# The opening jobs of an attention block, moved to another PSUM bank and one sequence earlier inside the feed-forward ahead of it

**Profile.** How to read it: one execution, slowest core, us unless ns; L and a number is a source line. 1 busy time by engine, 2 the same in 40 slices (tenths; PEclk the granted TensorE clock), 3 DMA queues, 4 the chain that set the end, 5 groups by cost and what they waited for, 6 DMA issues and landing times. The chain is left out here.

```text
span 3482.6 us, 70085 instructions
## 1 busy us (share of the span) xinstructions
PE 3049.3 (88%) x23640; PEld 2358.0 (68%) x23640; DVE 2696.7 (77%) x6902; ACT 2123.2 (61%) x5264; POOL 1576.3 (45%) x1287
## 2 busy tenths in 40 slices
PE   5998999999985999997789989888988993899998
PEld 3666666666664888887456656666665662788888
DVE  4666666666666999995688888888888883899997
ACT  3777777777772344343677777777778782344443
POOL 4323223232203555554135666655556655455554
PEclk9999999999996999998899999999999996999999
DMA  5354353543423000000434444444454441111100
GB/s 91 53 77 66 56 77 57 74 68 53 72 36 120 13 19 13 19 19 17 63 55 74 67 75 73 61 74 67 67 74 69 72 84 51 37 37 37 32 24 25
DMA packets 133654, 193.45 MB, mean 56 GB/s; under 512 B 15110, under 2 KB 81030, under 8 KB 132614
## 3 DMA queue, kind: packets, MB, share of 16 engines
q1 hardware_dynamic: 133302, 188.96, 31.8%
HBM read 45.12 MB, written 28.84 MB: 21 GB/s over the span
## 5 line engine op out<-in xcount | busy, mean ns | idle before, releaser
L476 ACT ACTIVATE a_probs<-a_probs,a_negmax 128x176 f32<-128x176 f32 (+4 forms) x1024 | 502.7, 491 | 250.5 <-DVE a_negmax L402 246.5
L402 DVE CUSTOM_DVE_ANT_0 a_probs<-a_mask,a_score 128x176 f32<-128x176 f32 (+4 forms) x1024 | 404.3, 400 | 308.2 <-PE a_turned L560 149.8
L560 PE MATMUL a_turned<-ident,a_probs 128*128 128x128 f32 (+1 forms) x2176 | 403.3, 279 | 52.2 <-DVE a_pT L411 25.6
L1996 DVE CUSTOM_DVE_ANT_0 b_u<-b_u,b_score 128x512 f32<-128x512 f32 x512 | 341.0, 682 | 130.1 <-PE b_score L2235 126.7
L2109 ACT ACTIVATE b_u<-b_u,b_negmax 128x512 f32<-128x512 f32 x512 | 367.1, 718 | 106.8 <-DVE b_negmax L1996 105.6
L1493 PE MATMUL f_y_bank<-f_wdT,f_hqT 128*128 128x256 f32 x1536 | 362.8, 387 | 41.7 <-ACT f_hqT L1424 38.3
L1288 POOL TENSOR_TENSOR f_hq<-f_h_mark,f_nscale 128x704 f32<-128x704 f32 x128 | 177.6, 1387 | 407.4 <-DVE f_h_mark L1357 407.4
L1988 DVE SCALAR_TENSOR_TENSOR b_u<-b_u,b_score 128x1024 f32<-128x1024 f32 x256 | 310.4, 1217 | 65.9 <-ACT b_u L2102 60.9
L2102 ACT ACTIVATE b_u<-b_score 128x1024 f32<-128x1024 f32 x256 | 261.9, 1024 | 158.6 <-PE b_score L2225 157.0
L1493 PEld LDWEIGHTS f_y_bank<-f_wdT,f_hqT 128*128 128x128 f32 x1536 | 288.7, 192 | 91.4 <-issue 56.8
L336 POOL COPY a_rec<-a_inv_sums 128x512 f32<-128x512 f32 x32 | 19.5, 610 | 703.4 <-DVE a_inv_sums L416 703.4
(11 more groups left out here) (271 smaller groups left out, 7274.0 us busy)
## 6 DMA issues: line engine op xcount, KB each, us to landing
b_stack<-b_part SPq DMA_DIRECT2D x192, 256.0 KB, 7.8
a_stack_q<-a_part SPq DMA_DIRECT2D x192, 128.0 KB, 4.4
a_wide_k<-a_part SPq DMA_DIRECT2D x96, 164.0 KB, 7.8
a_stack_k<-a_part SPq DMA_DIRECT2D x96, 128.0 KB, 4.7
xs<-in_x_dram SPq DMA_DIRECT2D x16, 512.0 KB, 10.4
x_before_b<-xs SPq DMA_DIRECT2D x16, 512.0 KB, 2.9
b_units<-b_hi_lo SPq DMA_DIRECT2D x128, 64.0 KB
b_xres<-x_before_b SPq DMA_DIRECT2D x16, 512.0 KB, 3.8
```

Of the source, the lines that this page charges most:

```text
L402: dve.tensor_tensor_reduce(out=probs[:, n % 2, j, 0:keys(n)], in0=mask_of(n), in1=score[j][:, 0:keys(n)], scale=-1.0, scalar=3.0e38, op0=A ...
L476: act.activation(probs[:, n % 2, j, 0:keys(n)], probs[:, n % 2, j, 0:keys(n)], ACT.Exp, bias=negmax[:, n, j:j + 1], scale=-1.0, accum_out= ...
L560: m = nc.tensor.transpose(turned[j % 2][0:rows, u, :], chunk(n, probs[:, n % 2, j, :], u), ident[:])
L1996: dve.tensor_tensor_reduce(out=u[:, n, j, :], in0=u[:, n, j, :], in1=score[:, j, :], scale=-0.05, scalar=3.0e38, op0=ALU.add, op1=ALU.min, ...
```

**Starting point.**

| what | us |
|---|---|
| median of 3 runs | 3481.36 (3473.24 to 3483.72) |
| profiled execution, its time / its span | 3484.37 / 3482.6 |
| PE, DVE, ACT, POOL busy over the span | 3049.3, 2696.7, 2123.2, 1576.3 |
| window 1500 to 1532: PE / DVE busy, granted clock | 29.89 / 31.07, 1.00 |
| window 1532 to 1564: PE / DVE busy, granted clock | 30.01 / 30.22, 1.00 |
| VectorE from its subtraction of tile (13,2) to that of (13,3): start, next start | 1540.56, 1550.05 |
| window 1564 to 1596: PE / DVE busy, granted clock | 21.55 / 17.37, 0.84 |
| window 1634 to 1650: PE / POOL busy, granted clock | 9.71 / 13.08, 0.85 |
| start of the gate product of (14,1), (14,2), (14,3) | 1566.73, 1583.26, 1597.25 |
| start of the gate product of (15,0), (15,1), (15,2), (15,3) | 1606.96, 1615.82, 1623.13, 1630.12 |
| up / down product of (15,1) | 2.17 / 2.75 |
| up product of (15,3): start, length | 1632.80, 2.17 |
| last down product of this feed-forward: start, length | 1657.10, 2.83 |
| first product of attention b | 1663.83 |

**Reference program.**

```python
x = x + attn_a(_layernorm(x), Wq, Wk, Wv, Wo)          # 16 heads, sparse masks
x = x + ffn(_layernorm(x), w_gate, w_up, w_down)       # the block touched
x = x + attn_b(_layernorm(x), ...)                     # its opening is done in the block above
x = x + ffn(_layernorm(x), w_gate, w_up, w_down)

def ffn(x, w_gate, w_up, w_down):                      # inner width 704
    gate = fp4_linear(x, w_gate)
    y = fp4_linear(x, w_up)
    h = silu(gate) * y
    return fp4_linear(h, w_down)                       # both operands rounded in blocks of 16

def attn_b(x, ...):
    qq = Q @ Wc2q + bc2q;  kq = K @ Wc2q + bc2q        # 8 numbers a head
    qn, kn = norm(qq), norm(kq)
    fid = (qq @ kq.T) / maximum(qn * kn, 1e-8)
    ...
```

**Change tried.** The jobs write into the first of the two gate banks instead of xT_bank. xT0, xT1 and B0 move from (14,1), (14,2), (14,3) to (13,1), (13,2), (13,3), N0 from (15,0) to (14,0), G0 from (15,4) to (15,0). On TensorE each stands behind the up product of its tile and ahead of the down product, waits for that tile's silu (which has read the gate bank), and the gate product of the next tile waits until the job's result has been read. On the other engines the partners move with them: the reads on VectorE stand behind the tile's hidden work, those on ScalarE behind move_hidden; the statistics, the norm and the standardising stand one sequence earlier, the four quarters of the inverse norms and the spread in sequence 14, the high and the low part in (15,1).

```diff
@@ -1303,13 +1303,13 @@
                     if head and s in (4, 5):
                         m = 4 * (s - 4) + n
                         pool.memset(head.units[:, m // 4, 2 * (m % 4):2 * (m % 4) + 2, :], 0.0)
-                    if head and (s, n) == (SEQS - 3, 3):
+                    if head and (s, n) == (SEQS - 4, 3):
                         head.pool_norm(pool)
-                    if head and s == SEQS - 1 and n < 4:
+                    if head and s == SEQS - 2:
                         head.pool_inverse(pool, n)
-                    if head and (s, n) == (SEQS - 1, 3):
+                    if head and (s, n) == (SEQS - 2, 3):
                         head.pool_spread(pool)
-                    if head and (s, n) == (SEQS - 1, 5):
+                    if head and (s, n) == (SEQS - 1, 1):
                         head.pool_low(pool)
 
             front.pool_norm(pool, 1)
@@ -1367,14 +1367,14 @@
                 for n, t, behind in slots(s):
                     if n < TILES and has(s + (n + 1) // TILES):
                         front_low(s + (n + 1) // TILES if n == 3 else s, (n + 1) % TILES)
-                    if head and (s, n) == (SEQS - 2, 3):
-                        head.vector_base(dve, xT_bank[:])
-                    if head and (s, n) == (SEQS - 1, 0):
-                        head.vector_norms(dve, xT_bank[:])
-                    if head and (s, n) == (SEQS - 1, 5):
-                        head.vector_units(dve, xT_bank[:])
                     if t is not None:
                         hidden(s, t)
+                    if head and (s, n) == (SEQS - 3, 3):
+                        head.vector_base(dve, gate[:, 0, :])
+                    if head and (s, n) == (SEQS - 2, 0):
+                        head.vector_norms(dve, gate[:, 0, :])
+                    if head and (s, n) == (SEQS - 1, 0):
+                        head.vector_units(dve, gate[:, 0, :])
                     if behind(3):
                         residual(*behind(3))
                     if n == 0 and has(s + 2):
@@ -1385,7 +1385,7 @@
                         front.vector_scales(dve, s + 2)
                     if behind(1):
                         round_hidden(*behind(1))
-                    if head and (s, n) == (SEQS - 3, 2):
+                    if head and (s, n) == (SEQS - 4, 2):
                         dve.wait_ge(s_add, TILES)
                         head.vector_statistics(dve, front.x_of(0))
 
@@ -1429,21 +1429,21 @@
                         front_move(s + (n + 1) // TILES if n == 3 else s, (n + 1) % TILES)
                     if t is not None:
                         do_silu(s, t)
-                    if head and (s, n) in ((SEQS - 2, 1), (SEQS - 2, 2)):
-                        head.scalar_input(act, xT_bank[:], n - 1)
-                    if head and (s, n) == (SEQS - 2, 3):
-                        head.scalar_square(act)
-                    if head and (s, n) == (SEQS - 1, 5):
-                        head.scalar_high(act)
                     if behind(3):
                         move_hidden(*behind(3))
+                    if head and (s, n) in ((SEQS - 3, 1), (SEQS - 3, 2)):
+                        head.scalar_input(act, gate[:, 0, :], n - 1)
+                    if head and (s, n) == (SEQS - 2, 0):
+                        head.scalar_square(act)
+                    if head and (s, n) == (SEQS - 1, 1):
+                        head.scalar_high(act)
                     if n == 0 and has(s + 1):
                         front.scalar_magnitude(act, s + 1)
                     if n == 2 and has(s + 2):
                         front.scalar_standard(act, s + 2)
                     if behind(1):
                         magnitude(*behind(1))
-                    if head and (s, n) == (SEQS - 2, 0):
+                    if head and (s, n) == (SEQS - 3, 0):
                         head.scalar_standard(act, front.x_of(0))
 
             front_move(0, 0)
@@ -1493,44 +1493,42 @@
                     m = mm(y_bank[:, 0:H], hqT[:, t % 2, c * P:(c + 1) * P], wdT[:, c, :], start=c == 0, stop=c == IC - 1)
                 m.then_inc(s_y, 1)
 
-            EARLY = {(SEQS - 2, 1): "xT0", (SEQS - 2, 2): "xT1", (SEQS - 2, 3): "B0", (SEQS - 1, 0): "N0",
-                     (SEQS - 1, 4): "G0"} if head else {}
-
-            def early(s, n):
-
-                job = EARLY[s, n]
-                pe.wait_ge(s_xTm, min(2 + tile(s, n), TILES * SEQS))
+            EARLY = {(SEQS - 3, 1): "xT0", (SEQS - 3, 2): "xT1", (SEQS - 3, 3): "B0", (SEQS - 2, 0): "N0",
+                     (SEQS - 1, 0): "G0"} if head else {}
+            EARLY_BEFORE = {divmod(tile(*at) + 1, TILES): job for at, job in EARLY.items()}
+
+            def early(s, t):
+
+                job, side = EARLY[s, t], gate[:, 0, :]
+                pe.wait_ge(s_silu, tile(s, t) + 1)
                 if job[0] == "x":
                     pe.wait_ge(head.s_xh, TILES)
-                    head.turn_input(xT_bank, int(job[2]))
+                    head.turn_input(side, int(job[2]))
                 elif job == "B0":
                     head.freed(pe, "xT0")
                     head.freed(pe, "xT1")
-                    head.project(xT_bank[:])
+                    head.project(side)
                 elif job == "N0":
                     pe.wait_ge(head.s_sq, 1)
-                    head.square_sums(xT_bank)
+                    head.square_sums(side)
                 else:
-                    head.freed(pe, "N0")
                     pe.wait_ge(head.s_rn8, 1)
-                    head.turn_norms(xT_bank)
+                    head.turn_norms(side)
 
             def body(s):
                 for n, t, behind in slots(s):
+                    if (s, t) in EARLY_BEFORE:
+                        head.freed(pe, EARLY_BEFORE[s, t])
                     if t is not None:
                         expand(s, t, 0)
-                    if (s, n) in EARLY and n < TILES:
-                        early(s, n)
                     if behind(3):
                         turn_hidden(*behind(3))
                     if t is not None:
                         expand(s, t, 1)
+                    if (s, t) in EARLY:
+                        early(s, t)
                     if behind(3):
                         down(*behind(3))
-                    if (s, n) in EARLY and n >= TILES:
-                        early(s, n)
-                    elif (s, n) in EARLY:
-                        head.freed(pe, EARLY[s, n])
                     if n in (0, 1):
                         front_turn(s, n + 2)
                     if n in (2, 3) and has(s + 1):
```

**After the run.** Change in run time: -0.32%.

The changed kernel takes 3469.47 us (median of 17 runs, 3465.4 to 3476.14) against 3481.36 us before (17 runs, 3473.24 to 3486.83): ratio 0.9968, 95% interval 0.9960 to 0.9976, that is 11.1 us less by the ratio (8.4 to 13.9). The forecast was 3467 us.

A forecast was written before the change was run, and what follows sets the result against it. VectorE was taken to set the pace up to the last three sequences of the first feed-forward, TensorE from sequence 14 on. Terms 15.5 + 8.5 - 4.5 - 5 = 14.5 us gained gave 3467 us, range 3455 to 3479.

The forecast's parts named there:

- Sequence 14 without holes: Tiles (14,1) to (14,3): without early turns, 9.5 us then some 7.4 each, so (15,0) starts about 15.5 us sooner.
- The tail without the last job: End of the first feed-forward: loses GpSimd wait 4.19 us, turn 1.08 and slow down product 5.46; 8.5 us gained.
- The jobs moved into sequence 13: Sequence 13 and (14,0): two turns, projection, norm sums now stand there, with the moved standardising; about 4.5 us lost.
- The last job keeps its wait: Behind the up product of (15,0): 3.9 us idle, 0.66 turn, some 2 us slower products; 5 us lost.
- The rival: Gate bank holds TensorE 3 us at each of five tiles, each hole costing 2.5 us more: 3494 us; slower, chance 0.05.

**Why the prediction was right.**

The cause of the gain: the jobs no longer stand between a tile's gate product and its up product. Before, TensorE stood still 6.01 and 4.44 us there, until VectorE had read the transpose bank, and VectorE then stood still 5.98 and 5.01 us for the up product that came late. VectorE before:

```profile
1574.42 0.42 DVE L1324 TENSOR_TENSOR f_xqT<-f_xT_bank,f_xqT 128x256 fp32r<-128x256 f32 x1 [0.36 <-ACT f_xqT L1401]
1580.83 0.89 DVE L1334 TENSOR_TENSOR f_hid<-f_silu,f_up 128x704 f32<-128x704 f32 x1 [5.98 <-PE f_up L1476]
...
1594.82 0.89 DVE L1334 TENSOR_TENSOR f_hid<-f_silu,f_up 128x704 f32<-128x704 f32 x1 [5.01 <-PE f_up L1476]
```

With the jobs behind the up product, in a gate bank already read, the gate products of sequence 14 came 7.31 us apart in place of 16.53 and 13.99. I compare the block's last four sequences, from the start of the first gate product of sequence 12 to the end of the last down product, and call this the stretch. With only the new place, in the old sequences, it took 153.6 us against 164.6 before and 150.0 with the full change; with only the earlier sequence and the old place it took 165.8 us.

The prediction put both holes down to VectorE's pace. That holds for the second, where VectorE was busy up to its read. For the first it does not: VectorE ended the previous tile at 1569.34 us, and its read at 1574.42 came right behind ScalarE's move of the same input (L1401), which stood behind a wait for GpSimd and 2.06 us of standardising. ScalarE before:

```profile
1570.42 1.06 ACT L1010 ACTIVATE f_x_mag<-f_xu 128x1024 f32<-128x1024 f32 x1 [7.28 <-POOL f_xu L955]
...
1572.06 2.06 ACT L1078 ACTIVATE b_xh_xT<-xs,b_shift,b_rstd 128x256 f32<-128x256 f32 x4
1574.03 0.36 ACT L1401 ACTIVATE f_xqT<-f_xT_bank 128x256 fp32r<-128x256 f32 x1
```

Silu of the tile stands right behind that move, so the new place could not remove this wait: with the new place alone the first turn still waited 3.61 us, and with the full change 3.62. TensorE makes its up product meanwhile.

The time said was 3467 us; measured were 3469.47 us, and the stretch was 14.6 us shorter where the sum had 14.5. Its four terms:

- **Sequence 14 without holes.** Said: 15.5 us gained, with 9.5 us for tile (14,1), since VectorE needs that long, and 7.4 for each of the next two; these three would give 15.9. Measured: 17.9 us, with 7.31, 7.31 and 7.69 us. VectorE did take 9.5 us (1577.71 to 1587.21 between two of its subtractions), but TensorE does not follow it tile by tile: its gate product of (14,2) started at 1580.62, 2.5 us behind the end of the first subtraction, and that of (14,3) at 1587.93, right behind the second. The step that took an engine's own tile time for the spacing of the other's products was 2.2 us off.
- **The tail without the last job.** Said 8.5 us gained, measured 8.2. The pieces named for it (4.19 of wait, 1.08 of turn, 2.71 of slow product) sum to 7.98, and something was to come off, so 8.5 does not follow from them. The turn of hidden rows behind the job, which took 1.48 us in place of 0.82, was left out; of the waits one came back, 1.60 us in place of 1.05.
- **The jobs moved into sequence 13.** Said 4.5 us lost, the jobs' own busy time; measured 6.1. Most of it is a wait that the sum put at nothing: the first turn waits 3.62 us for silu of its tile, and the down product behind it takes 3.95 us instead of 2.75, so the interval from gate (13,1) to gate (13,2) grew from 8.65 to 13.19 us. ScalarE waits until 1538.85 for GpSimd's division, then does a magnitude for the next input, one for the hidden tile and 2.06 us of standardising before that silu. With statistics, norm and standardising one slot sooner the wait on silu was gone, but the stretch was only 0.7 us shorter, as a new wait of 2.94 us for VectorE stood two tiles earlier.
- **The last job keeps its wait.** Said 5 us lost with 3.9 us of idle; measured 5.4 us with 4.83. The spread was taken to end 11.2 us after the up product of the last tile of the sequence, as in the tail before; it ended 12.3 us after. GpSimd computes the inverse norms in four pieces of 2.9 us beside the 2.8 us a tile that it has for the feed-forward, and in sequence 14 it also scales the next input (2.46 us); from 1587.43 us up to the spread it worked without idle time. With that job one tile later the stretch took 143.8 us and the kernel 3462.55 us. This is the largest part that the change left lying.

That the sum was met to 0.1 us is partly luck: the first term gained 2.4 us more than said, and the other three fell 2.3 us short together.

The rival said that the gate bank would hold up the next gate product in each of five tiles and bring 3494 us. The reads ended before TensorE was through with the down product and the input's turn behind it. For example VectorE's read of the projection ended at 1564.28, while TensorE was in the down product that it left at 1565.13, and the next gate product started at 1565.11 without idle time. In none of the five tiles did a gate product wait for the bank. With the standardising moved one such wait did show, of 1.18 us, so the margin is small.

ScalarE's silu was late with its input ready: in the trace it stands behind the standardising though the gate product had ended at 1537.3. By the Trainium skill (PSUM — Partial Sum Buffer, Engine vs sequencer instructions) the queues of ScalarE, VectorE and GpSimd are strict FIFO; the trace agrees.

The two long holes also slowed what came behind them: the granted clock was 0.84 from 1540 to 1551 us and 0.83 from 1600 to 1610, and 1.00 from 1551 to 1600; from 1535 to 1543 us, up to the end of the first hole, it was still 1.00, and from 1543 to 1551 it was 0.79. By the Trainium skill (TensorE: Matmul & The Clock Gate, What's actually happening) the clock has two levels, 1.2 and 2.4 GHz, and busyness sets which; the two lengths of one turn, 1.12 and 0.60 us, fit this.

What stays open: the whole program gained 8.4 to 13.9 us by the ratio, a little less than the 14.6 us of the stretch. In six traces the time from the first product of attention b to the start of the last down product of the program lies between 1808.3 and 1812.1 us, whatever the kernel, so the whole times do not settle whether any of the gain is given back. Nor do they show the 3.6 us that the earlier sequence adds to the new place in the traces: with the new place alone the kernel took 3467.86 us.

**What to carry to other kernels.**

A side job between two products that other engines alternate on costs twice: its own wait, and the wait of the engine that needs the second product. Put it behind the last product whose result others await, in a bank whose reader has already run in that tile; where that reader is late itself, the job waits for it (3.62 us here). Then place each job by the end of its slowest input chain: the spread of the norms ended 12.3 us after the up product of the last tile of sequence 14, so a slot 7.7 us after it must wait and one a tile later need not. When a job is moved sooner, follow its partners on the other engines as well, for their new neighbours decide what becomes late.

**What the runs showed of the hardware.**

- The length of a hole says little about what comes behind it. A turn and the down product behind it take 3.19 us together undisturbed. After 3.62 us of idle they took 4.85 us in one kernel and, after 3.61 us, 5.89 in another; after 4.83 us they took 4.74 and after 4.74 us 4.91. After a hole of 2.94 us a gate product took 3.32 us in place of 2.17; after one of 2.42 us the next up product kept its 2.16 us.
- GpSimd takes 2.89 to 2.93 us for a power of only 128x16 values, more than the 1.97 and 2.46 us of its products of 128x1024. Small operations of this kind are not small on that engine.
